# Edge stage: low parts of the edge features on VectorE, the additions one step earlier, the block offsets loaded between the fourth and fifth pair

## What was changed

The subtraction that makes `ea_lo` moves from GpSimd to VectorE, behind the logits of every second pair, three pairs ahead of use. In VectorE's order the addition of `agg_ps` moves from the step of the third pair (between factor and one-hots) to that of the second (between one-hots and logits). SyncE loads the block offsets and `meta_in` before the transfers of the fifth pair and not behind those of the sixth. VectorE's loop is turned by half a half step.

```diff
--- before.py
+++ after.py
@@ -1001,6 +1001,15 @@
                     sp.sem_inc(gate_sp, 1)
                     tiles = many(sp, tiles_in[0:1, h, 0:U:2], ET - 1)
                     for p in range(PAIRS):
+                        if p == PAIRS - 2:
+                            if not isinstance(half, int):
+                                sp.wait_ge(added, 2 * half - 2)
+                            with nc.allow_non_contiguous_dma(reason="twelve numbers"):
+                                sp.dma_start(blocks_in[:, h, :], item_tab[1, ds(half * U, U)].unsqueeze(0)) \
+                                    .then_inc(blocks_landed[h], 16)
+                            sp.dma_start(meta_in[:, h, :, :].rearrange("p k u -> p (k u)"),
+                                         meta_cols[ds(half, 1), :, U:3 * U].rearrange("a p m -> (a p) m")) \
+                                .then_inc(meta_landed[h], 16)
                         if p % 2 == 0:
                             group_done(sp, turned, half - 1, p // 2)
                             sp.dma_start(rel_in[:, p // 2, :],
@@ -1013,26 +1022,10 @@
                                          a["edge_attr_t"][ds(tiles[p] + k, 1), k * R:(k + 1) * R, :]
                                          .rearrange("a r e -> (a r) e")).then_inc(ea_landed[p], 16)
 
-                    if not isinstance(half, int):
-                        sp.wait_ge(added, 2 * half - 2)
-                    with nc.allow_non_contiguous_dma(reason="twelve numbers"):
-                        sp.dma_start(blocks_in[:, h, :], item_tab[1, ds(half * U, U)].unsqueeze(0)) \
-                            .then_inc(blocks_landed[h], 16)
-                    sp.dma_start(meta_in[:, h, :, :].rearrange("p k u -> p (k u)"),
-                                 meta_cols[ds(half, 1), :, U:3 * U].rearrange("a p m -> (a p) m")) \
-                        .then_inc(meta_landed[h], 16)
-
                 half_steps(sp, half_step)
 
             @block.gpsimd
             def _(pool):
-                def rest_of_edges(half, g):
-                    group_done(pool, ea_rounded, half, g)
-                    pool.sem_inc(gate_pool, 1)
-                    two = slice(2 * g, 2 * g + 2)
-                    pool.tensor_tensor(ea_lo[:, two, :], ea_in[:, two, :], ea_hi[:, two, :].bitcast(F32),
-                                       ALU.subtract).then_inc(ea_split[g], 1)
-
                 def half_step(h, half):
                     pool.wait_ge(src_landed[h], landed(h, half))
                     pool.sem_inc(gate_pool, 1)
@@ -1046,8 +1039,6 @@
                             pool.indirect_dma_start(kv_in[:, u, :], None, kv_table,
                                                     bass.IndirectOffsetOnAxis(ap=src_i[:, h, u:u + 1], axis=0)) \
                                 .then_inc(kv_landed[u], 16)
-                        if p % 2 == 0:
-                            rest_of_edges(half, p // 2)
 
                 half_steps(pool, half_step)
 
@@ -1215,6 +1206,12 @@
                         done(dve, logit_silu, at)
                         dve.tensor_tensor(factor[:, p % 3, :], gated[:, p % 3, :], meta_in[:, h, 1, 2 * p:2 * p + 2],
                                           ALU.mult).then_inc(factor_made[p % 3], 1)
+
+                def rest_of_edges(half, g):
+                    group_done(dve, ea_rounded, half, g)
+                    two = slice(2 * g, 2 * g + 2)
+                    dve.tensor_tensor(ea_lo[:, two, :], ea_in[:, two, :], ea_hi[:, two, :].bitcast(F32),
+                                      ALU.subtract).then_inc(ea_split[g], 1)
 
                 def one_hots(at):
 
@@ -1255,21 +1252,38 @@
                             dve.tensor_tensor(rows, rows, agg_ps[:, slot * D:(slot + 1) * D],
                                               ALU.add).then_inc(added, 1)
 
-                def half_step(h, half):
-                    for p in range(PAIRS):
+                AHEAD = 3
+
+                def steps(h, half, pairs, following):
+                    for p in pairs:
                         products(h, half, p)
                         factors(before(h, half, p, 1))
-                        add(before(h, half, p, SUM_LAG))
                         one_hots(before(h, half, p, 1))
+                        add(before(h, half, p, SUM_LAG - 1))
                         logits(h, half, p)
-
-                def drain(h, half):
-                    factors(before(h, half, 0, 1))
-                    one_hots(before(h, half, 0, 1))
-                    for lag in range(SUM_LAG, 0, -1):
-                        add(before(h, half, 0, lag))
-
-                half_steps(dve, half_step, drain)
+                        if p % 2:
+                            if p + AHEAD < PAIRS:
+                                rest_of_edges(half, (p + AHEAD) // 2)
+                            elif following:
+                                rest_of_edges(half + 1, (p + AHEAD - PAIRS) // 2)
+
+                early, late = range(PAIRS - AHEAD), range(PAIRS - AHEAD, PAIRS)
+                for g in range((AHEAD + 1) // 2):
+                    rest_of_edges(0, g)
+                steps(0, 0, early, True)
+                steps(0, 0, late, True)
+                steps(1, 1, early, True)
+                more = dve.value_load(n_run[0:1, 0:1], min_val=1, max_val=MAX_IT - 1)
+                with dve.Fori(0, more) as i:
+                    steps(1, 2 * i + 1, late, True)
+                    steps(0, 2 * i + 2, early, True)
+                    steps(0, 2 * i + 2, late, True)
+                    steps(1, 2 * i + 3, early, True)
+                end = 2 * more + 2
+                steps(1, 2 * more + 1, late, False)
+                factors(before(0, end, 0, 1))
+                one_hots(before(0, end, 0, 1))
+                add(before(0, end, 0, 1))
 
         q_room.close()
```

## The program it belongs to

```python
q, k, v = (x_norm @ W.T + b for W, b in ((Wq, bq), (Wk, bk), (Wv, bv)))
dk = silu(edge_attr @ Wdk.T + bdk)          # edge_attr: 100000 x 64
dv = silu(edge_attr @ Wdv.T + bdv)
attn = sum(q[dst] * k[src] * dk, axis=1)
attn = silu(attn) * cosine_cutoff(edge_weight)
msg = v[src] * dv * attn[:, None]
agg = segment_sum(msg, dst, num_segments=6250)
```

## The kernel as it stood

| | before |
|---|---|
| median of 3 runs | 2390.55 us (2389.98 to 2393.76) |
| the profiled execution | 2392.14 us, span 2390.4 us |
| busy over the span | PE 88%, DVE 78%, ACT 58%, POOL 60% |
| 600 to 900 us, inside the edge stage | PE 286.84, DVE 287.69, ACT 213.47, POOL 236.46 us busy of 300 |
| granted TensorE clock there | 1.00 |
| share of the DMA engines there | 0.78, 228 GB/s |

### Profiler output for the unedited kernel

The page is one execution under the profiler, slowest core; times in us unless marked ns, Lnnn a source line. Parts: engine busy times, 40 slices in busy tenths (PEclk is TensorE's granted clock), DMA queues, the critical chain, the costliest instruction groups (busy, mean ns, idle before and its releaser), DMA issues. The chain is left out here.

```text
span 2390.4 us, 57771 instructions
## 1 busy us (share of the span) xinstructions
PE 2100.4 (88%) x13709; PEld 1664.7 (70%) x13710; DVE 1857.6 (78%) x5305; ACT 1384.5 (58%) x2593; POOL 1444.9 (60%) x1488
## 2 busy tenths in 40 slices
PE   3785799999999999999999999676199999999998
PEld 1674566666666666666666666575199999999998
DVE  7576799999999999999999999576256656656654
ACT  0344676777767777767777776266244444444443
POOL 0454777777777777777777777256624435434422
PEclk6898899999999999999999999887599999999999
DMA  4554777777777778777887777553333233233222
GB/s 132 106 163 113 212 227 227 228 231 228 227 230 226 233 224 234 222 230 229 229 230 223 234 226 214 175 179 130 138 54 74 43 80 73 39 81 78 38 43 44
DMA packets 282769, 391.30 MB, mean 164 GB/s; under 512 B 74486, under 2 KB 212230, under 8 KB 282592
## 3 DMA queue, kind: packets, MB, share of 16 engines
q0 software_dynamic: 93216, 267.31, 39.9%
q1 hardware_dynamic: 182448, 117.02, 17.8%
q10 hardware_dynamic: 7056, 6.43, 1.0%
HBM read 333.89 MB, written 57.74 MB: 164 GB/s over the span
## 5 line engine op out<-in xcount | busy, mean ns | idle before, releaser
L1046 POOL DMA_INDIRECT kv_in<-kv_table,src_i x864 | 820.5, 950 | 273.3 <-issue 205.8
L1208 DVE TENSOR_TENSOR kv_in<-kv_in,dkv 128x1024 f32<-128x1024 f32 x432 | 525.8, 1217 | 23.0 <-ACT dkv L1087 20.1
L1087 ACT ACTIVATE dkv<-dkv 128x1024 f32<-128x1024 f32 x432 | 435.2, 1007 | 82.6 <-PE dkv L1125 67.1
L1165 PE MATMUL agg_ps<-kv_in,onehot 128*128 128x256 f32 x1728 | 450.1, 383 | 1.1 <-DVE onehot L1226 1.1
L1875 POOL DMA_INDIRECT out_x<-weighed,row_i x106 | 164.5, 1552 | 404.0 <-DVEq L2057 373.8
L1983 ACT ACTIVATE h_ps<-h_ps,b_cols 128x256 f32<-128x256 f32 x424 | 171.3, 446 | 302.6 <-PE h_ps L1935 302.5
L1236 DVE CUSTOM_DVE_ANT_0 kv_in<-kv_in,q_ps 128x256 f32<-128x256 f32 x864 | 326.3, 414 | 24.9 <-PE q_ps L1150 21.5
L1165 PEld LDWEIGHTS agg_ps<-kv_in,onehot 128*128 128x128 f32 x1728 | 295.0, 189 | 34.9 <-issue 1.9
L1226 DVE TENSOR_SCALAR onehot<-iota_free,meta_in,factor 128x128 f32<-128x128 f32 x864 | 270.3, 371 | 16.5
L1149 PEld LDWEIGHTS q_ps<-q_hi,onehot_t 128*128 128x128 f32 x864 | 162.1, 188 | 161.4 <-issue 161.4
L1149 PE MATMUL q_ps<-q_hi,onehot_t 128*128 x864 | 268.7, 333 | 3.1 <-issue 2.9
(11 more groups left out here) (315 smaller groups left out, 4601.8 us busy)
## 6 DMA issues: line engine op xcount, KB each, us to landing
rel_in<-rel_rows SPq DMA_DIRECT2D x216, 128.0 KB
ea_in<-in_edge_attr_t SPq DMA_DIRECT2D x864, 32.0 KB
xs<-slot_x SPq DMA_DIRECT2D x55, 272.0 KB
kv_in<-kv_table,src_i POOLq DMA_INDIRECT x864, 3.5
kv_table<-kv_out SPq DMA_DIRECT2D x49, 256.0 KB
w_raw<-in_w POOLq DMA_DIRECT2D x12, 1024.0 KB
agg<-in_x SPq DMA_DIRECT2D x7, 896.0 KB, 10.8
res_table<-agg ACTq DMA_DIRECT2D x49, 128.0 KB
```

The costliest lines, as they stand in the source:

```text
L1046: pool.indirect_dma_start(kv_in[:, u, :], None, kv_table, bass.IndirectOffsetOnAxis(ap=src_i[:, h, u:u + 1], axis=0)) \
L1087: act.activation(dkv[:, p % 3, :, :], dkv[:, p % 3, :, :], ACT.Silu).then_inc(dkv_silu[p % 3], 1)
L1165: mm = pe.matmul(agg_ps[:, ds(slot, D)], onehot[:, p % 3, k, :], kv_in[:, 2 * p + k, D:2 * D], start=False, stop=(p == PAIRS - 1 and k == 1))
L1208: dve.tensor_tensor(kv, kv, dkv[:, p % 3, :, :], ALU.mult).then_inc(kv_made[p % 3], 1)
```

## A guess before measuring

In the edge stage TensorE and VectorE, both nearly full, jointly set the pace. TensorE's 0.73 us wait goes, later logits cost perhaps 0.4, leaving some 0.2 us per half step, 15 us over 72: 2376 us, between 2355 and 2402.

## On the chip

Run time went up by 1.0%.

The kernel became slower by 1.0%: 2416.94 us as the median of 4 runs (2413.21 to 2417.98), against 2391.52 us (2389.98 to 2393.76, 4 runs). The ratio is 1.0103, with a 95% interval of 1.0085 to 1.0120. The profiled execution took 2413.21 us, its span 2411.4.

What follows compares the result with a forecast made beforehand.

Steps and rivals of the forecast that it cites:

- both TensorE and VectorE are nearly full and pace each other: Edge stage: TensorE and VectorE are both nearly full, and neither alone sets the pace.
- GpSimd's subtraction blocks the factor: VectorE's factor, 0.15 us undisturbed, lasts 0.60 until GpSimd's subtraction ends; moving that frees about 0.7 us per half step.
- the one-hots would give 0.3 us more: VectorE's one-hots: taking the subtraction off GpSimd frees perhaps 0.3 us per half step.
- a low part costs VectorE 0.33 us: Three added 128x256 operations on VectorE: estimated 0.33 us each, 1.0 us in all.
- VectorE's load would stay the same: VectorE in the edge stage: load stays near 16.8 us per half step of 17.15.
- the rival that blames the low parts: VectorE: low parts cost more than GpSimd's blocking did; part of the 2412 us counter-case; slower overall had chance 0.20.
- TensorE's wait of 0.73 us for the addition: TensorE, once per six pairs, waits 0.73 us until VectorE has emptied the accumulator; this wait goes.
- the logits behind the addition come about 0.7 us later and hold the next q rows for perhaps 0.4: VectorE's logits come about 0.7 us later behind the moved addition, holding TensorE's next q rows perhaps 0.4.
- right behind the sums: VectorE's addition of the accumulator moves one step forward, to directly after TensorE's sums.
- The sum of the forecast: Edge stage: TensorE's lost wait and the later logits leave some 0.2 us per half step, 15 us over 72.
- the earlier loads give nothing: The earlier load of offsets lies off the path and gives nothing.
- The prediction's own strongest counter-case: Low parts outweigh blocking and VectorE idles for the sums: 0.3 us more per half step, 2412 us; slower had chance 0.20.

## Review

### Why the prediction was wrong

The forecast was 2376 us, faster by 0.6%, with a range of 2355 to 2402. Measured were 2416.94 us, slower by 1.0%, so it missed in direction. The main cause is the place of the addition of `agg_ps` to `agg`: it now stands ahead of the second pair's logits in VectorE's order and waits there for the last sums of the old half step, while TensorE's q rows for the third pair wait for the logits behind it, 1.00 us once per half step. Exchanging addition and logits, with all else of the change kept, brought the time from 2416.94 to 2371.52 us; putting the additions back to their old place brought it to 2382.07.

Step by step:

- That both TensorE and VectorE are nearly full and pace each other held. VectorE was busy 16.55 us per half step of 17.26 before and 16.72 of 17.61 after.
- That GpSimd's subtraction blocks the factor, at a cost of 0.7 us per half step, held: the mean fell from 271 to 152 ns, six times 0.12 us. The factors before (minimum, median, maximum in ns):

```profile
L1216 DVE TENSOR_TENSOR factor<-gated,meta_in x208: 146/154/747, 602.1 to 1199.5; 128x2 f32<-128x2 f32 x104
```

The Trainium skill says in "SBUF — State Buffer", section "Who interferes with whom", that a VectorE instruction with two inputs in SBUF contends with a GpSimd instruction that reads SBUF, and one with at most one does not, outside its 2-port performance modes. The trace agrees: the factor (both inputs in SBUF) lasted up to 747 ns, and the product of 128x1024, with one input in PSUM, stayed within 1208 and 1224 ns.

- That the one-hots would give 0.3 us more did not hold: their mean fell from 371 to 365 ns, 12 x 0.006 = 0.07 us.
- That a low part costs VectorE 0.33 us held. From its start to the next operation's it takes 911.78 to 912.12, 0.34 us. That VectorE's load would stay the same held roughly: it rose from 16.55 to 16.72 us per half step. (The 16.8 of 17.15 that the forecast gives for it does not follow from its row, as 287.69 busy of 300 are 16.45 of 17.15.) With the additions put back and the low parts kept on VectorE the kernel took 2382.07 us, ratio 0.9941 (0.9919 to 0.9962): low parts and loads alone are a gain, and the rival that blames the low parts falls.
- That TensorE's wait of 0.73 us for the addition goes held. No row of it is left.
- The step that failed: "the logits behind the addition come about 0.7 us later and hold the next q rows for perhaps 0.4". The logits started 0.51 + 0.67 = 1.18 us behind the end of the one-hots, and the q rows waited 1.00. The two additions are the 0.67; the 0.51 is the idle time ahead of them. The forecast let the addition start "right behind the sums", at the moment that they end. It started 0.46 us later (909.97 to 910.43), while VectorE's sequencer handled two semaphore steps and the register arithmetic of the address. For its 0.4 the forecast gives no source; it supposes some 0.3 us of slack. In the old schedule there was more than that, as the second pair's logits ended (897.76) 1.0 us ahead of the third pair's q rows (898.75):

```profile
897.68 0.08 DVE L1236 DVE_READ_ACCUMULATOR2_ANT logit<- 128x1 f32 x1
...
898.75 0.39 PE L1149 MATMUL q_ps<-q_hi,onehot_t 128*128 x1
```

In the new one the sums hang on the second pair's q rows, and those on the first pair's logits (908.08, then 908.36), so all of the step lies on one chain and there is no such slack.

- The sum of the forecast was also off in itself: 0.73 less 0.4 leaves 0.33 us per half step, and it went on with 0.2.
- A term that was missing: TensorE now stands still 0.40 us at every second half step, at the turn of its loop, 0.20 us per half step. Before there was no such wait, nor is there one with the additions put back; there is where the addition stands behind the logits, so it isn't bound to the 1.00 us. The trace shows what comes late. At the turn TensorE's sequencer handles a branch (207 ns) and loads block offsets into registers (755 ns), and the next products stand behind that (PEldq is its sequencer):

```profile
L158 PEldq TENSOR_LOAD <-blocks_in x1: 755/755/755, 918.8 to 918.8; - x1
...
919.79 0.49 PE L1116 MATMUL dkv<-w_hi,ea_hi 64*128 64x512 f32 x2 [0.40 <-issue]
```

At each of the 17 turns between 600 and 1200 us the products start 0.26 us behind the end of this load. Here it ends at 919.5, and the sums queued before it have ended at 919.39. In the kernel before, at the turn at 732.5 us, the same load took as long (758 ns) but started at 732.9, with matmuls queued until 734.40, and cost nothing. The sequencer is later now because it had to wait for the last pair's logits, which ended at 917.50, only 0.3 us ahead of their q rows. This is read from the traces; no run tests it.

- That the earlier loads give nothing held: alone they gave a ratio of 0.9987 (0.9976 to 0.9999).

The corrected sum per half step: TensorE's wait of 0.73 us goes, 1.00 and 0.20 come, +0.47 us of standing still. The busy shares say the same: 300 - 286.84 of 300 before is 0.76 us idle per 17.26, 300 - 278.36 after is 1.27 per 17.61, +0.51. Its busy time fell by 0.16 us, from 16.50 to 16.34, of which about 0.1 is the record of the clearing matmul (500 to 395 ns, not at the head of a pause any more). What is left is 0.35 us, times 72 about 25 us, the measured difference. The prediction's own strongest counter-case had two parts and came to 2412 us: that the low parts cost VectorE more than the blocking did, and that VectorE idles until the sums end while TensorE waits for the logits. The second part is what took place; the first raised VectorE's busy time by 0.17 us per half step, but with the additions in their old place it was no loss.

One more thing that the prediction did not see is how the parts depend on each other. With the additions in the old place, moving the low parts and the loads changed 2394.19 to 2382.07 us, 12 us. With the additions in the new place the same two changed 2521.03 to 2416.94 us, 104 us. The traces show what differs: with the additions in the old place GpSimd's subtraction mostly lengthened the factor, by 0.7 us per half step together, and TensorE's q rows never waited; with the additions moved it lengthened the one-hots, by 1.5 us (mean 371 to 496 ns), and the q rows waited 2.2 us per half step. Why the subtraction then fell on the one-hots was not tested.

### What to carry to other kernels

When two engines alternate on a single buffer, follow the loop of waits through both program orders before an operation is moved: what it waits for may itself have been set going by the same engine only a moment before, and what stands behind it may be what the other engine needs next. An addition that nobody needs for another microsecond belongs behind the operation that the other engine waits for, even if its data are already near; here that exchange was worth 45 us. And when an operation waits for a semaphore and takes its address from a register, count the time from the end of what releases it to its start (0.46 us here) as well as its own duration.

### What the runs showed of the hardware

The delay from the end of the sums to the start of the addition was 0.46 us. The instructions of the addition's line between 908 and 911 us in the changed kernel (DVEq is VectorE's sequencer; min/median/max ns, first and last start):

```profile
L1252 DVEq FUSED_REGOPS  x2: 67/76/86, 910.3 to 910.5; - x2
L1252 DVE TENSOR_TENSOR agg<-agg,agg_ps x2: 414/418/421, 910.4 to 910.8; 128x256 f32 x2
L1252 DVEq ALU_OP  x1: 52/52/52, 910.2 to 910.2; - x1
```

The arithmetic runs from 910.2 on, behind the two semaphore steps at 910.0 and 910.1, so it isn't done ahead of the wait. In the kernel before, the same arithmetic ran at 898.8 to 899.1 while VectorE was still busy with the product and the factor, and cost nothing.

GpSimd's subtraction also lengthened one-hots, which have one input and two constants per partition: with only the additions moved they lasted up to 949 ns, and at most 574 with the low parts off GpSimd and the addition behind the logits. The Trainium skill lists `tensor_scalar`, in "SBUF — State Buffer", section "Who interferes with whom", among the operations that can take the port shared with GpSimd, when its operands meet the conditions for that. With only the additions moved, the second of two one-hots that together took 1.62 us ended within 0.1 us of GpSimd's subtraction, which agrees with it; the first was long as well (0.94 us), and had 0.2 us left when the subtraction's record began.

At the turn of its loop TensorE's sequencer took 755 to 758 ns, in the two turns read above, to load block offsets into registers. That cost nothing where enough matmuls were queued ahead of it, and 0.40 us where they were not.
